# A convolution block on one core: TensorE's steady steps put in a loop, and a smaller gather of first pixels

**Profile.** One profiled execution on the slowest core, in us unless ns is written; L12 is line 12 of the kernel. 1 busy time (PEld: TensorE's weight loads), 2 busy tenths in 40 slices (PEclk: granted clock), 3 DMA queues, 4 the chain that ended last, 5 costly groups with the idle time before them and its releaser, 6 DMA issues.

```text
span 731.2 us, 14304 instructions
## 1 busy us (share of the span) xinstructions
PE 629.5 (86%) x5740; PEld 259.7 (36%) x5740; DVE 684.2 (94%) x555; ACT 573.7 (78%) x702; POOL 574.7 (79%) x421
## 2 busy tenths in 40 slices
PE   1898999899999989999898888888888888888993
PEld 0333433333333333333333333333333333333331
DVE  6798999999999999999999999999999999999964
ACT  5776988888889888888987878877778778789730
POOL 6889788988888898888878877779777788798600
PEclk9999999999999999999999999999999999999998
DMA  9999999999999999999999999999999999999968
GB/s 355 421 424 354 389 425 427 431 425 431 426 429 431 431 426 428 432 429 428 426 433 428 429 428 432 429 428 430 431 429 427 431 429 432 416 425 355 427 265 327
DMA packets 28467, 303.53 MB, mean 415 GB/s; under 512 B 6705, under 2 KB 10097, under 8 KB 10993
## 3 DMA queue, kind: packets, MB, share of 16 engines
q1 hardware_dynamic: 28256, 302.48, 98.4%
q10 hardware_dynamic: 144, 0.13, 0.1%
HBM read 151.60 MB, written 150.99 MB: 414 GB/s over the span
## 4 chain that ended last, share of the span: by engine, by line
DVE 48%; DMA 26%; issue 11%; POOL 7%; PE 5%; SPq 1%; ACT 1%; DVEq 0%; POOLq 0%; ACTq 0%
DVE x_sb L511 25%; DVE strip_max L472 20%; DMA x_out<-x_sb 13%; DMA x_sb<-x_in 11%; POOL sums L317 5%; PE c_ps L623 2%; DMA tapsel<-tapsel_in 1%; POOL x_sb L297 1%; PE ab_ps L600 1%; PE ab_ps L611 1%; DVE tapw L504 1%; DVE tapsel L499 1%; PE ab_ps L583 1%; PE ab_ps L591 0%; DVE fbias L494 0%
## 5 line engine op out<-in xcount | busy, mean ns | idle before, releaser
L511 DVE SCALAR_TENSOR_TENSOR x_sb<-c_ps,zbias,x_sb 128x1536 f32<-128x1536 f32 x190 | 342.1, 1801 | 8.4 <-PE c_ps L623 8.4
L472 DVE TENSOR_REDUCE strip_max<-x_sb 128x3 f32<-128x1536 f32 x192 | 332.5, 1735 | 0.2 <-DMA x_sb<-x_in 0.2
L317 POOL TENSOR_TENSOR sums<-sums,x_sb 128x1152 f32<-128x1152 f32 x120 | 317.5, 2646 | 13.2 <-POOL sums L317 0.4
L384 ACT ACTIVATE squares<-x_sb,ref 128x2304 bf16<-128x2304 f32 x128 | 282.5, 2207 | 23.1 <-DMA x_sb<-x_in 21.2
L623 PE MATMUL c_ps<-fields,tapw 32*128 32x384 f32 x1520 | 181.8, 532 | 16.5 <-DVE x_sb L511 15.0
L317 POOL TENSOR_TENSOR sums<-x_sb 128x1152 f32<-128x1152 f32 x60 | 159.8, 2664 | 43.9 <-DMA x_sb<-x_in 43.9
L583 PE MATMUL ab_ps<-x_sb,w_fold 128*32 128x480 f32 (+2 forms) x1536 | 157.6, 536 | 17.2 <-ACT fields L420 15.5
L408 ACT ACTIVATE f_sb<-ab_ps,fbias 128x480 f32<-128x480 f32 (+1 forms) x192 | 118.0, 633 | 60.3 <-PE ab_ps L583 55.8
L600 PE MATMUL ab_ps<-f_sb,stw 128*32 128x392 f32 x1152 | 140.8, 501 | 4.5 <-ACT f_sb L408 4.5
L611 PE MATMUL ab_ps<-s_sb,const_sb 32*128 32x384 f32 x1152 | 136.6, 485 | 6.0 <-ACT s_sb L415 5.9
L623 PEld LDWEIGHTS c_ps<-fields,tapw 32*128 32x128 f32 x1520 | 64.8, 183 | 84.6 <-DVE x_sb L511 81.6
(11 more groups left out here) (54 smaller groups left out, 223.1 us busy)
## 6 DMA issues: line engine op xcount, KB each, us to landing
x_out<-x_sb SPq DMA_DIRECT2D x62, 2304.0 KB, 25.6
x_sb<-x_in SPq DMA_DIRECT2D x50, 2304.0 KB, 27.9
x_sb<-x_in SPq DMA_DIRECT2D x24, 1152.0 KB, 21.9
x_sb<-x_in SPq DMA_DIRECT2D x6, 768.0 KB, 8.6
x_out<-x_sb SPq DMA_DIRECT2D x6, 768.0 KB, 6.7
const_sb<-const_in SPq DMA_DIRECT2D x1, 352.5 KB, 10.6
const_sb<-const_in ACTq DMA_DIRECT2D x1, 128.0 KB, 5.2
w_sb<-w_in SPq DMA_DIRECT2D x1, 64.0 KB, 10.7
```

What stands on the lines that cost most here:

```text
L317: nc.gpsimd.tensor_tensor(to, quarter(h, 0) if j == 1 else to, quarter(h, j), ALU.add).then_inc(summed, 1)
L384: nc.scalar.activation(squares[:], half(h)[:, j * QPIX:(j + 1) * QPIX], ACT.Square, bias=ref[:, m:m + 1], scale=-1.0, accum_out=stats_of(m ...
L472: nc.vector.tensor_reduce(strip_max[:, p, :], blocks, AX.XY, ALU.max).then_inc(maxed, 1)
L511: nc.vector.scalar_tensor_tensor(part, c_banks(h, g)[:, :, 0:GPIX], zbias[:], part, ALU.add, ALU.add).then_inc(c_added, 1)
```

**Starting point.**

| What | Value |
|---|---|
| Time, median of 3 (lowest to highest) | 732.85 us (732.75 to 732.93) |
| The profiled execution's own time | 733.01 us |
| Its span in the profile | 731.2 us |
| TensorE (PE) busy | 629.5 us, 86% |
| VectorE (DVE) busy | 684.2 us, 94% |
| ScalarE (ACT) busy | 573.7 us, 78% |
| GpSimd (POOL) busy | 574.7 us, 79% |
| Moved by DMA | 303.53 MB, mean 415 GB/s |
| Packets, of these under 512 B | 28,467, 6,705 |
| Instructions counted | 14,304 |

**Task.**

```python
def _L0_conv_ref(x, w1, b1, wk, bk, b_adap, w_fuse, b_fuse):
    N, C, H, W = x.shape
    Cm = w1.shape[0]                                   # 32
    f = relu(_conv1x1(x, w1, b1))
    pooled = x.reshape(N, C, K, H // K, K, W // K).max(axis=(3, 5))
    g = relu(_conv1x1(pooled, w1, b1))
    W_dyn = wk[None, None, :, None, None] * g[:, :, None, :, :] + bk[None, None, :, None, None]
    y = conv3x3(f, W_dyn) + b_adap[None, :, None, None]      # one set of filters per image
    return _conv1x1(y, w_fuse, b_fuse)

x = x + _L0_conv_ref(_gn(x), w1, b1, wk, bk, b_adap, w_fuse, b_fuse)   # _gn: 32 groups, eps 1e-5
```

**Patch.** TensorE's program is cut into three parts: steps 0 and 1 written out, then a loop of three trips over a body of twenty steps (2 to 61), then steps 62 to 64 written out. In the loop each wait compares with a value worked out from the trip's number. `pixels` is now zeroed on VectorE, and only one channel of each group of four is fetched, for images 2 to 31 (32 x 30 elements of 4 bytes), right after the loads of halves 2 and 3; the average over four is then multiplied by four, so `ref` of these images is the first pixel of the group's first channel. The third-last half is now also stored in three groups.

```diff
 GROUPS = 3
-GROUPED = 2
+GROUPED = 3
...
+BODY = HALVES * SLOTS
+TRIPS = STEPS // BODY
...
-REFS = 4
+REFS = 2
...
             def load_pixels():
+                sp.wait_ge(pixels_zeroed, 1)
                 with nc.allow_non_contiguous_dma(reason="the first pixel of each image"):
-                    sp.dma_start(pixels[:], x_d.rearrange("n p w -> p n w")[:, :, 0]).then_inc(pixels_loaded, 16)
+                    sp.dma_start(pixels[0:P:GROUP, REFS:N],
+                                 x_d.rearrange("n p w -> p n w")[0:P:GROUP, REFS:N, 0]
+                                 ).then_inc(pixels_loaded, 16)
 
             for h in range(HALVES):
                 for j in range(3):
@@ -260,14 +269,14 @@
             sp.dma_start(tapsel[:], tapsel_d).then_inc(w_loaded, 16)
             for h in range(HALVES, SLOTS - 1):
                 load(h)
+                if h == HALVES + 1:
+                    load_pixels()
             sp.wait_ge(totalled, HALVES)
             load(SLOTS - 1)
 
             for h in range(STEPS - GROUPED):
                 store(h)
-                if h == 0:
-                    load_pixels()
-                elif h < DEEP:
+                if 0 < h < DEEP:
                     load(h - 1 + SLOTS)
                 elif DEEP < h < STEPS - SLOTS - 2:
                     load(h - 2 + SLOTS)
...
             nc.vector.memset(stats[:], 0.0).then_inc(stats_zeroed, 1)
+            nc.vector.memset(pixels[:], 0.0).then_inc(pixels_zeroed, 1)
...
             def take_ref(m):
                 dve.wait_ge(ref_summed, m + 1)
-                end = N if m == REFS else m + 1
-                nc.vector.tensor_copy(ref[:, m:end], ref_ps[:, m:end]).then_inc(ref_ready, 1)
+                if m == REFS:
+
+                    nc.vector.tensor_scalar(ref[:, m:N], ref_ps[:, m:N], float(GROUP), 0.0, ALU.mult, ALU.add
+                                            ).then_inc(ref_ready, 1)
+                else:
+                    nc.vector.tensor_copy(ref[:, m:m + 1], ref_ps[:, m:m + 1]).then_inc(ref_ready, 1)
 
...
+            IMAGES = BODY // HALVES
+
+            def need(s, count, trip, more):
+                if trip is None:
+                    wait(pe, s, count)
+                else:
+                    pe.wait_ge(s, trip * more + count)
+
+            def conv_a(t, u, trip):
                 n, k = t // HALVES, t % HALVES
                 r, rows = AUNITS[u]
                 if u == 0:
-                    wait(pe, fields_ready, t)
-                    pe.wait_ge(fold_ready, n + 1)
+                    need(fields_ready, t, trip, BODY)
+                    need(fold_ready, n + 1, trip, IMAGES)
...
             def conv_c(h, g, trip):
                 to = c_banks(h, g)
                 if g == 0:
-                    pe.wait_ge(fields_ready, h + 1)
-                    pe.wait_ge(tapw_ready, h // HALVES + 1)
+                    need(fields_ready, h + 1, trip, BODY)
+                    need(tapw_ready, h // HALVES + 1, trip, IMAGES)
...
-            for t in range(STEPS + 1):
+            def step(t, trip):
                 n, k = t // HALVES, t % HALVES
...
+            for t in range(HALVES):
+                step(t, None)
+            with pe.Fori(0, TRIPS) as trip:
+                for t in range(HALVES, HALVES + BODY):
+                    step(t, trip)
+            for t in range(HALVES + BODY * TRIPS, STEPS + 1):
+                step(t, None)
```

More of the change, by code:

```diff
@@ L133, in conv_kernel @@
         zb_ready = sem("zb_ready")
+        pixels_zeroed = sem("pixels_zeroed")
         pixels_loaded = sem("pixels_loaded")
@@ L567, in _ @@
         def _(pe):
-            def conv_a(t, u):
+            IMAGES = BODY // HALVES
[5 more added lines that the diff above has]
+            def conv_a(t, u, trip):
                 n, k = t // HALVES, t % HALVES
@@ L593, in rouse, with project @@
                 last.then_inc(roused, 1)
-            def project(t):
-                pe.wait_ge(f_ready, NA * (t + 1))
+            def project(t, trip):
+                need(f_ready, NA * (t + 1), trip, NA * BODY)
                 for kh in range(3):
@@ L604, in project, with spread @@
                 last.then_inc(st_summed, 1)
-            def spread(t):
-                pe.wait_ge(st_ready, t + 1)
+            def spread(t, trip):
+                need(st_ready, t + 1, trip, BODY)
                 for kw in range(3):
@@ L614, in spread, with conv_c @@
                 last.then_inc(b_summed, 1)
-            def conv_c(h, g):
+            def conv_c(h, g, trip):
                 to = c_banks(h, g)
                 if g == 0:
-                    pe.wait_ge(fields_ready, h + 1)
-                    pe.wait_ge(tapw_ready, h // HALVES + 1)
+                    need(fields_ready, h + 1, trip, BODY)
+                    need(tapw_ready, h // HALVES + 1, trip, IMAGES)
                 for q in range(CHUNKS):
@@ L635, in sum_ref, with sum_stats @@
                                      ).then_inc(ref_summed, 1)
-            def sum_stats(m):
-                pe.wait_ge(squared, HALVES * SQUARES * (m + 1))
+            def sum_stats(m, trip):
+                need(squared, HALVES * SQUARES * (m + 1), trip, HALVES * SQUARES * IMAGES)
                 if m == 0:
@@ L641, in sum_stats, with sum_gates, sum_tapw @@
                     pe.wait_ge(first_by_dve, 1)
-                wait(pe, totalled, HALVES * m)
+                need(totalled, HALVES * m, trip, HALVES * IMAGES)
                 nc.tensor.matmul(stat_ps, avgp, stats_of(m), start=True, stop=True
                                  ).then_inc(stat_summed, 1)
-            def sum_gates(n):
-                pe.wait_ge(fold_ready, n + 1)
-                pe.wait_ge(pooled_ready, n + 1)
+            def sum_gates(n, trip):
+                need(fold_ready, n + 1, trip, IMAGES)
+                need(pooled_ready, n + 1, trip, IMAGES)
                 nc.tensor.matmul(gate_of(n), w1_fold[:, n % 2, :], pooled[:, n % 2, 0:TAPS + 1], start=True,
                                  stop=True).then_inc(gates_summed, 1)
-            def sum_tapw(n):
-                pe.wait_ge(tapsel_ready, n + 1)
+            def sum_tapw(n, trip):
+                need(tapsel_ready, n + 1, trip, IMAGES)
                 nc.tensor.matmul(tapw_ps, tapsel[:], wf_sb[:], start=True, stop=True
@@ L666, in _ @@
             pe.wait_ge(ref_ready, 2)
-            sum_stats(0)
+            sum_stats(0, None)
             rouse(1)
@@ L670, in _ @@
             pe.wait_ge(mean_ready, 1)
-            sum_gates(0)
+            sum_gates(0, None)
             pe.wait_ge(stw_ready, 1)
-            for t in range(STEPS + 1):
+            def step(t, trip):
                 n, k = t // HALVES, t % HALVES
@@ L677, in _ @@
                     for u in range(NA):
-                        conv_a(t, u)
+                        conv_a(t, u, trip)
                 if ab:
-                    wait(pe, c_added, GROUPS * (t - 1))
+                    need(c_added, GROUPS * (t - 1), trip, GROUPS * BODY)
                 if k == 0 and n < N:
-                    pe.wait_ge(tapsel_ready, n + 1)
+                    need(tapsel_ready, n + 1, trip, IMAGES)
                 if k == 1 and n + 2 <= REFS:
@@ L686, in _ @@
                 if k == 1 and 1 < n + 1 < N:
-                    sum_stats(n + 1)
+                    sum_stats(n + 1, trip)
                 if c:
-                    conv_c(t - 1, 0)
+                    conv_c(t - 1, 0, trip)
                 if ab:
-                    project(t)
-                wait(pe, c_added, GROUPS * (t - 1) + (1 if ab else 0))
+                    project(t, trip)
+                need(c_added, GROUPS * (t - 1) + (1 if ab else 0), trip, GROUPS * BODY)
                 if k == 1 and 1 < n + 1 < N:
-                    pe.wait_ge(mean_ready, n + 2)
+                    need(mean_ready, n + 2, trip, IMAGES)
                 if t == 1:
-                    sum_stats(1)
+                    sum_stats(1, None)
                 if c:
-                    conv_c(t - 1, 1)
+                    conv_c(t - 1, 1, trip)
                 if ab:
-                    spread(t)
-                wait(pe, c_added, GROUPS * (t - 1) + (2 if ab else 1))
+                    spread(t, trip)
+                need(c_added, GROUPS * (t - 1) + (2 if ab else 1), trip, GROUPS * BODY)
                 if t == 1:
@@ L706, in _ @@
                 if k == 1 and 1 < n + 1 < N:
-                    sum_gates(n + 1)
+                    sum_gates(n + 1, trip)
                 if k == 0 and n + 2 <= REFS:
@@ L710, in _ @@
                 if k == 0 and n < N:
-                    sum_tapw(n)
+                    sum_tapw(n, trip)
                 if c:
-                    conv_c(t - 1, 2)
+                    conv_c(t - 1, 2, trip)
                 if t == 1:
-                    sum_gates(1)
+                    sum_gates(1, None)
+            for t in range(HALVES):
[5 more added lines that the diff above has]
+                step(t, None)
```

**Effect.** New time over old: 1.0051, so slower.

The changed kernel takes 737.15 us (median of 12 runs, 733.15 to 739.37) against 732.80 us for the kernel before in the same comparison (12 runs, 732.48 to 733.50). The ratio is 1.0051, with a 95% interval of 1.0035 to 1.0068: slower by about half a per cent. The forecast was 729.6 us, faster.

What follows compares the result with a forecast made beforehand. It took VectorE to bound the kernel until about 400 us, then the transfer queue's pace. From 732.85 us, less 3.8 for the gather, plus 0.6 for the loop's exit, it forecast 729.6 us, range 727.6 to 733.0.

Steps and rivals of the forecast that it cites:

- the one on the jumps: TensorE's jumps back near 265 and 480 us: over 20 us of queued transfers absorb a few us' pause, costing nothing.
- the body would be fetched again in each trip: TensorE's loop of twenty steps: its instructions are fetched again each trip, so no gain from 0.75 MB of fetches, 0.4% share.
- strongest way to slower: Trips wait several us for instructions, VectorE can't make up the second pause, exit's hits last chain: 735 us; slower chance 0.12.
- The transfers' time: Steady part: VectorE follows the queue's pace from about 400 us, so queue work saved before then moves the end.
- The gather: Transfers at 60 to 90 us: gather costs 5.0 us; 960 elements among first loads cost 1.2, removing 3.8 us.
- The grouped store of the third-last half: Near the kernel's end: storing the third-last half in groups counts as nothing.
- The loop's exit: At about 700 us, where TensorE's chain runs without gaps: leaving the loop costs 0.6 us.

**Why the prediction was wrong, and what in it was right.**

**The main cause.** The two jumps back of TensorE's loop made the kernel slower. With the change's gather and stores kept and TensorE's steps written out, the kernel took 729.25 us; with two trips, so one jump back, 731.42 us; with the change's two jumps 737.15 us. So the jumps cost 7.9 us. The smaller gather alone, on top of the kernel before, took 729.16 us against 732.82 us, a gain of 3.7 us. The difference of the two, 4.2 us, is close to the measured loss of 4.35 us.

**The step that failed** is the one on the jumps: "a pause of a few us costs nothing", as over 20 us of transfers were queued. It was wrong in the size of the pause, and in what absorbs one. At each jump TensorE stood 5.1 to 5.4 us, and again 1.8 to 2.3 us after 17 recorded matmuls. The granted clock fell to 0.50 at about 265 us, while TensorE stood idle, and came back at about 275 us; that is the lower of its two levels (1.2 GHz against 2.4 GHz). The chain's pieces of line 607, the line of `conv_a`, took 3.07 and 2.29 us there, where the same matmuls took 2.22 us in a kernel at the full clock. Together VectorE stood about 10.3 us at each jump. The queue did have the work that the forecast gave it: it ran on at 429 GB/s at 260 to 280 us. But VectorE finished nothing for it to store while it stood, and at 280 to 300 us it fell to 347 GB/s. SyncE's longest wait for an addition to store was 19.2 us between 255 and 350 us, where it was 9.9 us with the steps written out. What makes a pause up is VectorE's own idle time later on, and the forecast did not add that up against two pauses.

**Why a jump is that dear.** The packets of the instruction queue (q8) show a fetch in each gap. The two rows below are from the transfers of the changed kernel, the first of the stretch 264.0 to 264.5 us, the second of 269 to 270 us (packets, MB, share of the 16 engines):

```profile
q8 instruction: 1, 0.02, 11.0%
```

```profile
q8 instruction: 1, 0.02, 5.5%
```

TensorE started again at 266.76 and at 272.01 us, two to three us after each; at the second jump the packets are at 485.5 to 486 and 491 to 492 us, and the starts at 488.22 and 493.90 us. Such packets come in the written-out version too, some 12 to 17 us apart around 260 us and without a gap of TensorE; here they come 5.5 to 7 us apart (257, 264, 269.5 and 276.5 us). With no jump the kernel fetched 46 of them, with one 49, with two 51. A small loop of four matmuls, at the same two steps and with one jump back each, cost 0.24 us in all, within the spread of the runs, and the loop of sixty steps in one trip cost nothing. So what costs is going back over a long body, and the trace fits one reason: its first instructions are no longer on the engine, and TensorE stands while they are fetched. No run changed the fetch by itself, so this reason is read from the times of the packets. The forecast was right that the body would be fetched again in each trip: three trips over twenty steps fetched no fewer packets than the steps written out. It counted that as no gain, and left out the wait for the fetch.

The Trainium skill, "Runtime: NRT & Kernel Launch", section "Instruction fetch mechanics", has the rule: the engine runs ahead through instructions in order in 16 KiB blocks, and a taken branch to a block that isn't at hand waits for that block's transfer. The trace agrees for the first gap, of 5.4 us, with a packet of 0.02 MB in it. The second gap, of 1.8 us, also has one, but TensorE was by then running on in order. The same skill, "Advanced Engine Details and Errata", section "Control Flow Timing", gives a branch about 51 ns and a compare with branch about 108 ns; the 0.24 us for the two small loops is no more than a few of these, and the 10.3 us of the jump over twenty steps is not made of them.

**Why two jumps cost more than twice one.** VectorE's idle time in the profile is span less busy time: 727.1 - 683.5 = 43.6 us without a jump, 730.0 - 682.8 = 47.2 us with one, 735.6 - 682.4 = 53.2 us with two. One pause of 10.7 us (in that kernel) added 3.6 us, two of 10.3 us added 9.6 us; the rest replaced waits that VectorE would have had elsewhere, most of them late in the kernel. Its short late waits come to 10.9 us without a jump, 5.6 us with one and 1.4 us with two. With one jump they were still there at 600 to 650 us (VectorE busy 46.66 of 50 us), so the transfers still set the end. The price was of the size of what they had lost: they fell to 372 GB/s over 280 to 300 us and 420 GB/s over the next 50, a loss of 2.7 + 1.0 = 3.7 us, for 2.2 us measured. With two jumps VectorE was busy 49.86 of 50 us at 600 to 650 us, with no reserve left, and the limit had passed from the transfers to VectorE. The second pause found 5.6 - 1.4 = 4.2 us of waits to use up, which leaves 10.4 - 4.2 = 6.2 us; the second jump cost 5.7 us. The forecast had named this as its strongest way to slower: a wait of several us for instructions, and a second pause that VectorE can't make up, for 735 us. These two steps came true; its third, a cost of the loop's exit, did not, and it stood within a chance of 0.12 for slower.

**What was right.** The transfers' time set the end of the kernel before, and queue time saved early moved it. The gather was sized at 5.0 us of lost transfer time, of which 960 in 4,096 elements stay, a gain of 3.8 us; alone it measured 3.7 us. The grouped store of the third-last half was counted as nothing; put into the kernel before alone, it gave 733.28 us against 732.82 us, a ratio of 1.0007 (0.9997 to 1.0017).

**What was mis-sized without effect.** The loop's exit was given 0.6 us; with one trip of sixty steps the kernel took 729.18 us against 729.25 us written out, so it is nothing.

**What stays open.** How the 10.3 us divide between the two fetches and the lower clock was read from the trace (7.2 us of gaps, the rest mostly slow matmuls) and not isolated. Why the first packet comes only two to three us after TensorE's last matmul before the jump is not shown; that the full data queue holds it up was not tried. Why a second gap follows is not shown either. Of the first pause of 10.7 us the late waits took 5.3 us and the time 2.2 us; VectorE had also idled 1.7 us less in the first 90 us of that profile, and the rest is not accounted for. The changed kernel's runs spread over 6.2 us, with one jump over 1.6 us, without one over 0.7 us. The slower of its runs had the lower mean granted clock, 0.978 at 739.37 us and 0.985 at 733.15 us, which would fit longer pauses; but only one of them was traced, so what differs is open.

**What to carry to other kernels.**

A loop on an engine whose body is long is a fetch at each trip: look in the chain of waits for "issue" at the jump and for instruction packets beside it, and price it by what the engines downstream lose, here 10.3 us a jump for gaps of 5.4 and 1.8 us. In this kernel a pause was absorbed only out of idle time that came later, and each pause used some of it up; so the second cost more than the first (5.7 us against 2.2 us), and the written-out program was the faster one. A gather of single elements is worth cutting where the transfer queue sets the end: by the dip of the transfers, 4,096 elements of 4 bytes had cost 5.0 us for 16 KB.

**What the runs showed of the hardware that was not expected.**

- Going back over a body of twenty steps stopped TensorE twice, 5.4 and 1.8 us, with 17 recorded matmuls between; a jump over four matmuls of the program showed no gap at all.
- TensorE's granted clock fell to 0.50 in the first gap, at about 265 us, and stayed there until about 275 us, so that the matmuls between the gaps and after the second took about twice as long too (5.36 us against 2.22 us).
- The engine's waits against values computed from the trip's number cost nothing: 729.18 us with them in sixty steps, 729.25 us without.
- With the jumps back the time varied: 733.15 to 739.37 us over 12 runs, where the kernel before spans 732.48 to 733.50 us.
